# A new opening for a spiking recurrent block: slab 0 loaded once in row order and transposed on TensorE

### Which function is being tuned?

```python
# x: (T, B, N, D) = (32, 8, 256, 512), float32
xn = (x - m) / sqrt(v + 1e-5)        # m, v for each t and each 2 of the 8 b: 128 groups of 512 rows
inp = einsum('tbnd,de->tbne', xn, W_lif) + b_lif
def step(mem, i_t):                  # over t
    mem = mem + (i_t - mem) / 2
    s = sigmoid(4 * (mem - 1)); sp = s + ((mem > 1) - s)
    return mem * (1 - sp), sp
g = xn * (1 - sp)
out = x + einsum('tbnd,dp->tbnp', g, W_rec) + b_rec
```

### What does the change do?

Slab 0's x is loaded once, in row order, in four row tiles of 256 KB, all from SyncE's queue. ScalarE reorders the columns of each tile, TensorE transposes the raw tiles into PSUM against an identity that GpSimd writes, and ScalarE normalises out of PSUM into `first_xn`. VectorE makes both parts from there. The mean and variance come from one matmul with two columns behind a centre taken from the first tile; VectorE computes the scale's inputs. The second load of slab 0 for the residual goes away: the same tile stays in `nat_ring[0]`. The first `lif` passes run in the order in which parts arrive; tile e = 2 of slab 0 uses the spare PSUM bank; `rec` of slab 0 is finished before `lif` of slab 1. The orders of loads and of slabs 1 to 3 on all engines change with it.

```diff
@@ sync
-            for h in range(Q):
-                sp.dma_start(blk_ring[0][h * QUAD:(h + 1) * QUAD, :M // 2], x_blk[0, h][:, :M // 2]).then_inc(first_loaded[0], 16)
+            for j in range(TPP):
+                sp.dma_start(first_x[:, j, :], x_nat[0, :, j]).then_inc(first_loaded[j], 16)
             for h in range(Q):
                 sp.dma_start(raw_w_lif[h * QUAD:(h + 1) * QUAD], w_lif_rows[h]).then_inc(w_lif_loaded, 16)
             load_mem(0)
-            load_blk(0, 1)
             for h in range(Q):
                 sp.dma_start(raw_w_rec[h * QUAD:(h + 1) * QUAD], w_rec_rows[h]).then_inc(w_rec_loaded, 16)
+            load_blk(0, 1)
             sp.dma_start(b_rec_bc[:], b_rec.partition_broadcast(P)).then_inc(b_rec_loaded, 16)
+            sp.wait_ge(first_transposed, C)
+            load_blk(0, 2)
             load_mem(1)
-            load_blk(0, 2)
-            first_nat(0)
+            sp.wait_ge(lo_ready, C)
+            load_blk(0, 3)
             load_mem(2)
-            load_blk(0, 3)
             first_nat(1)
...
@@ scalar
+            def sort_first(j):
+
+                act.wait_ge(first_loaded[j], 16)
+                rows = first_sorted[:].rearrange("p m f -> p (m f)")[:, j * D:(j + 1) * D]
+                nc.scalar.activation(rows.rearrange("p (c q i) -> p c q i", c=C, q=Q),
+                                     first_x[:, j, :].rearrange("p (q c i) -> p c q i", c=C, q=Q), ACT.Copy).then_inc(first_sorted_ready, 1)
...
             def normalise_chunk(c):
 
+                act.wait_ge(first_transposed, c + 1)
                 act.wait_ge(shift_ready, 1)
-                part = blk_ring[0][:, :, c * QUAD:(c + 1) * QUAD]
-                nc.scalar.activation(part, part, ACT.Identity, bias=shift[:, 0:1], scale=rstd[:, 0:1]).then_inc(first_xn_ready, 1)
+                part = first_xn[:].rearrange("p m f -> p (m f)")[:, c * R:(c + 1) * R]
+                nc.scalar.activation(part, chunk_ps(0, c), ACT.Identity, bias=shift[:, 0:1], scale=rstd[:, 0:1]).then_inc(first_xn_ready, 1)
...
@@ vector
             def first_statistics():
 
                 for j in range(TPP):
...
+                    dve.wait_ge(first_loaded[j], 16)
+                    nc.vector.bn_stats(chunk_stats[:, j, :], first_x[:, j, :]).then_inc(chunks_counted, 1)
+                dve.wait_ge(mean_ready, 1)
+                nc.vector.tensor_scalar(first_centre[:], stat_ps[:, 0:1], -1.0, None, ALU.mult).then_inc(first_centre_ready, 1)
...
+            def first_scale():
+                dve.wait_ge(var_ready, 1)
+                nc.vector.tensor_copy(first_moments[:], stat_ps[:, 2:4]).then_inc(first_moments_ready, 1)
...
+            def first_hi(c):
+                dve.wait_ge(first_xn_ready, c + 1)
+                nc.vector.tensor_copy(xT[0][:, 0, c, :], first_xn[:].rearrange("p m f -> p (m f)")[:, c * R:(c + 1) * R]).then_inc(first_hi_ready, 1)
+
+            def first_lo(c):
+                dve.wait_ge(first_hi_ready, c + 1)
+                nc.vector.tensor_tensor(xT[0][:, 1, c, :], first_xn[:].rearrange("p m f -> p (m f)")[:, c * R:(c + 1) * R],
+                                        xT[0][:, 0, c, :].bitcast(f32), ALU.subtract).then_inc(lo_ready, 1)
...
             first_statistics()
+            first_scale()
             dve.wait_ge(w_lif_loaded, 16 * Q)
...
+            w_lif_hi(0)
+            first_hi(0)
+            w_lif_hi(1)
+            first_lo(0)
+            for c in range(1, C):
+                first_hi(c)
+                first_lo(c)
+            transpose_mem(0, range(2))
+            spike(0, 0, 0)
+            spike(0, 0, 1)
+            transpose_mem(0, range(2, C))
+            spike(0, 0, 2)
+            spike(0, 0, 3)
...
+            output(0, 0, 0)
+            output(0, 0, 1)
+            output(0, 0, 2)
+            chunks_in_turn(1)
...
@@ tensor
+            def first_transposes(j):
+
+                pe.wait_ge(first_sorted_ready, j + 1)
+                rows = first_sorted[:].rearrange("p m f -> p (m f)")[:, j * D:(j + 1) * D]
+                for c in range(C):
+                    done = nc.tensor.transpose(chunk_ps(0, c)[:, j * P:(j + 1) * P], rows[:, c * P:(c + 1) * P], identity[:])
+                    if j == TPP - 1:
+                        done.then_inc(first_transposed, 1)
...
+                hi_hi(0)
+                hi_lo(0)
+                hi_hi(1)
+                hi_lo(1)
+                hi_hi(2)
+                lo_hi(0)
+                lo_hi(1)
+                hi_lo(2)
+                hi_hi(3)
+                lo_hi(2)
+                lo_hi(3)
+                hi_lo(3)
...
-            warm_up(20)
-            first_mean()
-            warm_up(4)
-            first_variance()
-            warm_up(16)
+            warm_up(8)
+            pe.wait_ge(identity_ready, 2)
+            first_transposes(0)
+            first_centre_product()
+            for j in range(1, TPP):
+                first_transposes(j)
+                warm_up(1)
+            first_moments_product()
+            warm_up(8)
             first_lif_products()
             lif_product(0, 0, 2)
-            means(0, 1, 1)
             lif_product(0, 0, 3)
+            first_rec_products()
+            rec_product(0, 0, 2, range(2))
             variances(0, 1, 1)
-            first_rec_products()
+            rec_product(0, 0, 2, range(2, C))
+            rec_product(0, 0, 3)
             lif_product(0, 1, 0)
             lif_product(0, 1, 1)
...
```

More of the change, by code:

```diff
@@ L68, in lif_block @@
         first_stats = sb("first_stats", [P, 2])
-        first_off = sb("first_off", [P, 1])
-        first_square = sb("first_square", [P, 1])
+        first_pair = sb("first_pair", [P, 2])
+        first_moments = sb("first_moments", [P, 2])
+        first_centre = sb("first_centre", [P, 1])
+        first_neg_var = sb("first_neg_var", [P, 1])
+        identity = sb("identity", [P, P])
         minus_half = sb("minus_half", [P, 2])
@@ L94, in lif_block @@
         out_stored = [sem(f"out_stored{i}") for i in range(SLOTS)]
-        first_loaded = [sem(f"first_loaded{i}") for i in range(2)]
+        first_loaded = [sem(f"first_loaded{j}") for j in range(TPP)]
         last_stored = sem("last_stored")
@@ L106, in lif_block @@
         first_counted = sem("first_counted")
-        first_off_ready = sem("first_off_ready")
+        first_centre_ready = sem("first_centre_ready")
+        first_pair_ready = sem("first_pair_ready")
+        first_moments_ready = sem("first_moments_ready")
+        first_neg_var_ready = sem("first_neg_var_ready")
+        identity_ready = sem("identity_ready")
+        first_sorted_ready = sem("first_sorted_ready")
+        first_transposed = sem("first_transposed")
         first_xn_ready = sem("first_xn_ready")
+        first_hi_ready = sem("first_hi_ready")
         wl_hi_ready = sem("wl_hi_ready")
@@ L172, in chunk_ps, with is_extra, y_bank @@
             return extra_ps[:] if c == 2 else xT_ps[:, c % 3, :]
+        def is_extra(b, q, e):
+            return is_step(b, q, 0, 1) and e == 2
+        def y_bank(b, q, e):
+            return extra_ps if is_extra(b, q, e) else y_ps[e % 2]
         def dma_count(b, q, inc=16):
@@ L180, in blk_count, with nat_count, dve_chunks @@
             return dma_count(b, q, BLK_INC) - (BLK_INC if q % SLOTS == 0 else 0)
+        def nat_count(b, q):
+            return dma_count(b, q) - (16 if q % SLOTS == 0 else 0)
+        def dve_chunks(b, q):
+            return (b + q) * C - C
         @block.sync
@@ L296, in scales @@
                 pool.wait_ge(rstd_ready, b + q + n)
+                if is_step(b, q, 0):
+                    pool.wait_ge(neg_mean_ready, 1)
                 nc.gpsimd.tensor_tensor(shift[:, cols], neg_mean[:, cols], rstd[:, cols], ALU.mult).then_inc(shift_ready, n)
             def add_bias(b, q, j):
-                if j == 0:
-                    pool.wait_ge(nat_loaded[q % SLOTS], dma_count(b, q))
+                if is_step(b, q, 0):
+                    if j == 0:
+                        pool.wait_ge(first_sorted_ready, TPP)
+                        pool.wait_ge(chunks_counted, TPP)
+                elif j == 0:
+                    pool.wait_ge(nat_loaded[q % SLOTS], nat_count(b, q))
                 rows = nat_ring[q % SLOTS][:, j, :]
@@ L325, in _ @@
                 w_lif_lo(e)
-            scales(0, 1, 1)
-            for k in range(2):
+            for k in range(3):
                 pool.wait_ge(wr_hi_ready, k + 1)
@@ L334, in _ @@
                 add_bias(0, q, 1)
-                scales(0, q + 2, 1)
+                scales(0, q + 1, 1)
                 add_bias(0, q, 2)
                 add_bias(0, q, 3)
[L338 to L341, removed]
+            for j in range(TPP):
+                add_bias(0, 2, j)
+            scales(0, 3, 1)
+            add_bias(0, 3, 0)
+            add_bias(0, 3, 1)
+            scales(0, 4, 1)
+            add_bias(0, 3, 2)
+            add_bias(0, 3, 3)
+            scales(0, 5, 1)
```

(166 more changed lines are left out.)

89 lines of the change are left out of this document (43 added, 46 removed).

### What does the profiler show before the change?

How to read it: one execution, slowest core, us unless ns; L and a number is a source line. 1 busy time by engine, 2 the same in 40 slices (tenths; PEclk the granted TensorE clock), 3 DMA queues, 4 the chain that set the end, 5 groups by cost and what they waited for, 6 DMA issues and landing times.

```text
span 2812.8 us, 37523 instructions
## 1 busy us (share of the span) xinstructions
PE 2803.2 (100%) x12356; PEld 2315.5 (82%) x12356; DVE 2286.7 (81%) x2332; ACT 1445.8 (51%) x1915; POOL 902.8 (32%) x660
## 2 busy tenths in 40 slices
PE   9999999999999999999999999999999999999999
PEld 6888888888888888888888888888888888888887
DVE  7988888788888888888878888888888887888885
ACT  6655455554555455545555455545554555545541
POOL 3523323233133232332323313323233232331331
PEclk9999999999999999999999999999999999999999
DMA  9776677666666667667666676666765666667651
GB/s 220 188 171 156 140 156 153 157 140 144 165 150 147 141 157 154 154 140 157 154 155 140 145 159 156 146 141 159 152 153 140 159 152 155 140 146 162 155 128 62
DMA packets 450523, 425.48 MB, mean 151 GB/s; under 512 B 32576, under 2 KB 318272, under 8 KB 450496
## 3 DMA queue, kind: packets, MB, share of 16 engines
q1 hardware_dynamic: 448832, 424.60, 66.4%
q10 hardware_dynamic: 1664, 0.53, 0.1%
HBM read 290.72 MB, written 134.34 MB: 151 GB/s over the span
## 4 chain that ended last, share of the span: by engine, by line
PE 98%; SPq 1%; DMA 0%; DVE 0%; issue 0%; POOL 0%; ACT 0%; DVEq 0%; ACTq 0%; POOLq 0%
PE r_ps L852 16%; PE r_ps L854 16%; PE r_ps L853 16%; PE y_ps L794 16%; PE y_ps L795 16%; PE y_ps L796 16%; SPq L187 1%; DMA nat_ring<-in_x_dram 0%; SPq L242 0%; POOL nat_ring L304 0%; SPq L252 0%; SPq L248 0%; SPq L246 0%; DVE nat_ring L661 0%; DVE xT_ps L593 0%
## 5 line engine op out<-in xcount | busy, mean ns | idle before, releaser
L304 POOL TENSOR_TENSOR nat_ring<-nat_ring,b_rec_bc 128x512 f32<-128x512 f32 x512 | 833.8, 1666 | 27.4 <-DMA nat_ring<-in_x_dram 27.4
L794 PE MATMUL y_ps<-xT,wl 128*128 128x512 f32 x2048 | 798.1, 390 | 1.1 <-DVE xT L623 0.6
L796 PE MATMUL y_ps<-xT,wl 128*128 128x512 f32 x2048 | 796.8, 389 | 0.0
L795 PE MATMUL y_ps<-xT,wl 128*128 128x512 f32 x2048 | 796.8, 389 | 0.0
L852 PE MATMUL r_ps<-wr,gated 128*128 128x512 f32 x2040 | 793.9, 389 | 0.3 <-DVE nat_ring L661 0.3
L854 PE MATMUL r_ps<-wr,gated 128*128 128x512 f32 x2040 | 793.6, 389 | 0.0
L853 PE MATMUL r_ps<-wr,gated 128*128 128x512 f32 x2040 | 793.6, 389 | 0.0
L358 ACT ACTIVATE xT<-xT_ps 128x1024 fp32r<-128x1024 f32 x252 | 259.2, 1029 | 914.5 <-DVE xT_ps L593 914.5
L648 DVE SCALAR_TENSOR_TENSOR gated<-state,xT 128x1024 fp32r<-128x1024 f32 x512 | 662.9, 1295 | 17.5
L295 POOL TENSOR_TENSOR rstd<-var_eps,minus_half 128x2 f32<-128x2 f32 (+1 forms) x67 | 48.1, 718 | 1810.0 <-ACT unused_stat L396 1765.6
L646 DVE TENSOR_TENSOR state<-y_ps,state 128x512 f32<-128x512 f32 x512 | 348.7, 681 | 306.8 <-PE y_ps L796 306.6
(11 more groups left out here) (61 smaller groups left out, 1045.6 us busy)
## 6 DMA issues: line engine op xcount, KB each, us to landing
nat_ring<-in_x_dram SPq DMA_DIRECT2D x128, 1024.0 KB, 8.8
blk_ring<-in_x_dram SPq DMA_DIRECT2D x508, 256.0 KB, 5.9
out_dram<-nat_ring SPq DMA_DIRECT2D x127, 1024.0 KB, 4.4
sums_all<-sums_dram SPq DMA_DIRECT2D x60, 128.0 KB, 5.2
squares_all<-squares_dram SPq DMA_DIRECT2D x60, 128.0 KB, 5.5
nat_ring<-in_L_conv_tr_mx_dram SPq DMA_DIRECT2D x16, 256.0 KB, 10.1
state<-in_L_conv_W_lif_dram SPq DMA_DIRECT2D x4, 256.0 KB, 8.2
state<-in_L_conv_W_rec_dram SPq DMA_DIRECT2D x4, 256.0 KB, 8.1
```

The source lines that it names most:

```text
L304: nc.gpsimd.tensor_tensor(rows, rows, b_rec_bc[:], ALU.add).then_inc(residual_ready, 1)
L794: nc.tensor.matmul(y_ps[e % 2][:], wl[:, 1, k, cols], hi[:, k, :], start=k == 0, stop=False)
L795: nc.tensor.matmul(y_ps[e % 2][:], wl[:, 0, k, cols], lo[:, k, :], start=False, stop=False)
L796: return nc.tensor.matmul(y_ps[e % 2][:], wl[:, 0, k, cols], hi[:, k, :], start=False, stop=k == C - 1)
```

### How fast was the old version?

| what | value |
| --- | --- |
| time, median of 3 runs | 2814.23 us (2814.01 to 2814.6) |
| profiled execution: time / span | 2814.72 us / 2812.8 us |
| TensorE busy | 2803.2 us, 100% of the span |
| TensorE weight loads | 2315.5 us, 82% |
| VectorE / ScalarE / GpSimd busy | 2286.7 us (81%) / 1445.8 us (51%) / 902.8 us (32%) |
| chain that ended last | PE 98%, SPq 1% |

### What did the forecast say?

TensorE was taken to bound the kernel. Start -3.6, making of parts +0.6, grown gaps +1.5, vanished gaps -1.5 sum to about -3 us; with some further relief 3.4 us less: 2810.8 us, range 2808.0 to 2813.6.

### Faster or slower?

The kernel now needs 1.2% more time.

The changed kernel takes 2848.31 us (median of 4 runs, 2847.42 to 2849.81) against 2814.19 us before: ratio 1.0122, 95% interval 1.0109 to 1.0135. It is 34.1 us slower. The forecast was 2810.8 us.

A forecast was written before the change was run, and what follows sets the result against it.

The forecast's parts named there:

- TensorE is bound to the end: Whole kernel: TensorE busy almost without a gap after its first real matmul; only an earlier start and early gaps move time.
- The statistics: Slab 0's opening: statistics end about 1.7 us sooner, normalising at about 12.5 us, matmuls near 13.8 us, 3.6 us sooner.
- VectorE's making of parts: Start of slab 0: it paces the first 24 matmuls, which gives back about 0.6 us.
- named that as a risk: First 24 matmuls: were the granted clock to stay at 0.52 through them, most of the gain would go.
- gaps at slab 1 and later: TensorE after the start: slab 1's later preparation adds about 1.5 us of gaps; about 1.5 us of others go away.
- further relief of 0.4 us: End of the sum: some unspecified further relief takes the gain from about 3 to 3.4 us.
- the 1 MB less of DMA: Loads: at 209 GB/s, 1 MB less frees about 5 us for loads that are not last here.
- The strongest other way: Slabs 1 and 2: the new order leaves VectorE late by more than the start gains, for 2816 us.

### Why was the prediction wrong?

The main cause of the slowdown is an order on GpSimd. Before a slab can be normalised, GpSimd works out its scale from the variance. The change moved the scale of slab q + 1 behind bias additions of slab q, for slabs 2 to 4; before, it stood behind those of an earlier slab or fewer of them. GpSimd took its instructions in the order of its program, and that bias addition waits for slab q's load in row order, which in turn waits for VectorE to transpose the state that lay in the same buffer. So for three slabs in a row a tiny operation (0.55 us) stood behind a transpose, a load of 6 to 10 us and 2.5 to 6 us of additions, while its own input had been there for 8.0, 6.0 and 11.9 us (59.08 to 67.09, 83.90 to 89.87, 103.22 to 115.11 us). Normalising, VectorE's transposes and TensorE all follow from that scale. With the scales put ahead of the additions and nothing else altered, 24.4 of the 34.1 us came back (2823.89 us); with the same late order of the scales put into the kernel before, alone, that kernel lost 28.3 us (2842.99 us).

The steps of the prediction, one by one (lead and lag tell how much earlier or later the n-th real matmul starts than in the kernel before):

- That TensorE is bound to the end and that only the start and the gaps ahead of the steady state can move the time: right. From the 313th matmul on the distance to the kernel before stays at 35.1 to 35.2 us.
- The statistics: the prediction had normalising begin at about 12.5 us and matmuls at 13.8 us. They began at 12.25 and 14.47 us. The mechanism and nearly the size were right; that the size came so near is partly luck, since the same opening began its matmuls at 12.92 us in the kernel with the scales moved ahead.
- That VectorE's making of parts gives back about 0.6 us within the first 24 matmuls: mis-sized nearly tenfold. The lead of 2.95 us became a lag of 2.8 us, 5.7 us given back. The cast was priced at 0.38 us from a row of the kernel before (13.26 to 14.02 us) in which GpSimd did not yet subtract: it had one operation on a single column from 13.50 us and began on the weights at 14.34 us. In the new opening GpSimd subtracts weights beside it, and casts took 1.36 to 1.50 us and a subtraction 1.64 us. With GpSimd held back there, casts of the parts took 0.42 us throughout and the 24th matmul began 3.6 us sooner, at 20.86 us. In the changed kernel the granted clock was also 0.50 to 0.55 from 15 to 25 us, and pairs of matmuls took 1.22 us; the prediction named that as a risk. With more dummy matmuls the first pairs took 0.73 us, but the clock fell again and the 24th was no earlier, so the clock's own share stays open.
- That gaps at slab 1 and later grow by about 1.5 us and about as much goes away elsewhere: this is the step that failed. In place of a balance of nothing, the lag grew by 32.4 us behind the 24th matmul: 3.0 us up to the 144th, where the prediction had set 1.5 us of growth against 1.5 us of relief, and 29.4 us more at slabs 2 to 4, where the late scales held TensorE. The prediction counted what each engine does and how long, and followed slab 1's chain on ScalarE and VectorE; the lines that changed GpSimd's order were not priced at all, and GpSimd's busy share of 32% gives no hint of them. The further relief of 0.4 us in the sum rests on no row.
- That the 1 MB less of DMA frees time for loads "that are not last here": the loads did become last. DMA moved 7 GB/s from 50 to 60 us, while SyncE waited for buffers.
- The strongest other way named VectorE late by its new order, at 2816 us. The kernel was slower by another way and by far more: VectorE stood idle for 6.89 us before slab 2's transposes, it didn't lack time. Its order had a part all the same: it transposes slab 1's state up to 58.25 us, up to 41.55 us before, and so slab 1's row-order load is issued at 58.28 us in place of 46.48 us. With the scales ahead of the additions this load was just as late (57.13 us), and 24.4 us were back all the same.

The Trainium skill's "SBUF — State Buffer", in "Who interferes with whom", says that VectorE and GpSimd share a pair of SBUF ports as an exclusive lock, that a VectorE cast which uses both port pairs holds it or waits for it for a whole instruction, and that a VectorE operation with two SBUF inputs contends with a GpSimd operation that reads SBUF. The trace agrees: 0.42 against 1.36 to 1.50 us for the cast, 0.69 against 1.64 us for the subtraction. The old opening's subtractions read one input from PSUM, the new one's read both from SBUF.

What stays open: with the scales early and the two engines apart the kernel is still 0.23% slower than before (interval 0.13 to 0.33%). It leads by 1.9 us at the 24th matmul, lags by 1.0 us at the 144th and by 4.2 us in the steady state. Between the 24th and the 144th TensorE waits 0.82 us for ScalarE's first part of W_rec, 0.78 us for GpSimd's second, 0.84 us for an output of VectorE and 1.07 us for slab 1's first part; the changed kernel loses the same 3.0 us there, so the late scales have no share in it. The 3.1 us behind it were not taken apart, and SyncE's order was not tried by itself.

### What carries over to other kernels?

When a change moves instructions on an engine that has much idle time, read what each small operation now stands behind: GpSimd took its program in order, and three operations of 0.55 us on the way to the bottleneck, each behind a wait for a load, cost 24 to 28 us here. Follow such a chain through the buffer that the load must wait for; two waits that look harmless alone, here the state in the load's buffer and the scale behind the load, can close into one serial chain for each slab. And price a VectorE operation by a row in which GpSimd does what it will do beside it, above all when its operands move from PSUM to SBUF.

### What did the runs show of the hardware?

A VectorE cast of 128 x 512 from SBUF to SBUF took 0.42 us alone and 1.36 to 1.50 us while GpSimd subtracted in SBUF; a subtraction with both inputs in SBUF 0.69 and 1.64 us. The slow cast from 13.06 to 14.42 us met a GpSimd subtraction that had begun before it and ended at 14.14 us; in the kernel with the scales moved alone, a cast that began at 12.45 us, 0.16 us before GpSimd's, took 0.42 us.

TensorE, which had been without work from 12.05 to 14.47 us, went on at a granted clock of 0.50 (the lower of its two levels) from 15 to 20 us, against 0.84 from 10 to 15 us: a pair of matmuls took 1.22 us there, and 0.62 us at 25.36 us. In and behind the wait of 11.84 us that ended at 120.28 us the granted clock was 0.50 from 114 to 126 us.
